# Gate and up products of the experts as three fp32r products of high and low parts

### What is the reference?

```python
def reference(x, ctx, ...):
    x = x + _L0_xattn_ref(_layernorm(x), ctx, ctx, ...)      # cross attention
    x = x + _L0_attn_ref(_layernorm(x), ...)                 # attention inside each token, and its feed-forward
    x = x + _L0_ffn_ref(_layernorm(x), ...)                  # router, experts, shared experts
    return x

def _L0_ffn_ref(x, gate_weight, bias, experts_gate_up, experts_down, ...):
    scores = jax.nn.sigmoid(xf @ gate_weight.T)              # 512 tokens x 32 experts
    ...                                                      # best 4 of 8 groups, then best 6 experts
    combine = zeros((T, E)).at[arange(T)[:, None], topk_idx].add(tw)
    def expert_step(acc, inp):
        gu, dn, c = inp
        g = xf @ gu[:I].T                                    # 512 -> 256
        u = xf @ gu[I:].T
        o = jax.nn.silu(g) * u @ dn.T                        # 256 -> 512
        return (acc + c[:, None] * o, None)
    routed, _ = jax.lax.scan(expert_step, zeros_like(xf), (experts_gate_up, experts_down, combine.T))
    shared_out = (silu(xf @ shared_gate_w.T) * (xf @ shared_up_w.T)) @ shared_down_w.T
    return (routed + shared_out).reshape(b, s, h)
```

### What was edited?

The gate and up weights are loaded to `gu_raw`. ScalarE rounds each block's weights (128x2048) to fp32r into `gu_hi`, three buffers; VectorE subtracts three quarters of that from the raw weights and GpSimd the last quarter, in place (`gu_lo` lies on `gu_raw`). ScalarE copies the transposed rows to `xT_hi`, and VectorE subtracts that from PSUM into `xT_lo`, two buffers. `gate_up` multiplies each of its four parts by `mm3`: high x high, high x low, low x high, instead of one float32 product. Splits of the weights run two (VectorE, GpSimd) or three (ScalarE) blocks ahead. `pick` is made by one comparison of 128x512 with broadcast operands instead of four of 128x128, into two buffers instead of six. Most unchanged lines are left out.

```diff
         def sem(name):
...
 
-        w_gu = sb("e_w_gu", [P, U, KD, 2 * I])
+        gu_raw = sb("e_gu_raw", [P, U, KD, 2 * I])
+        gu_lo = nc.alloc_sbuf_tensor_at("e_gu_lo", [P, U, KD, 2 * I], F32R, offset=nc.sbuf_base - 4 * U * KD * 2 * I)
+        gu_hi = sb("e_gu_hi", [P, 3, KD, 2 * I], F32R)
+        gu_hi_2 = nc.sbuf_base - 4 * KD * 2 * I
+        assert 4 * T * 4 <= 4 * KD * 2 * I
         w_dn = sb("e_w_dn", [P, U, I // P, D])
...
         rel = sb("e_rel", [P, U, TT])
-        pick = sb("e_pick", [P, U, TT, P], F32R)
+        pick = sb("e_pick", [P, 2, TT, P], F32R)
         facts = sb("e_facts", [P, U, TT, NF], F32R)
...
         xg = sb("e_xg", [P, U, D])
-        xT = sb("e_xT", [P, U, D])
+        xT_hi, xT_lo = (sb(f"e_xT_{n}", [P, 2, D], F32R) for n in ("hi", "lo"))
         mix, mix2 = sb("e_mix", [P, U * (D + 2 * I)]), sb("e_mix2", [P, 2 * U * I])
...
         turns_, nturn_f = sb("r_turns", [P, NBLK // U]), sb("r_nturn", [P, 1])
-        s_sg, s_t1, s_hid = sb("r_sg", [P, 2, T]), sb("r_t1", [P, 2, T]), sb("r_hid", [P, 2, 2, T])
+        s_sg, s_t1 = (nc.alloc_sbuf_tensor_at(f"r_{n}", [P, 2, T], F32, offset=gu_hi_2 + 8 * T * i) for i, n in enumerate(("sg", "t1")))
+        s_hid = sb("r_hid", [P, 2, 2, T])
         ps = ctx.enter_context(nc.psum_tensor("ps_e", [P, 8, 512], F32))
...
         far_done, row_out_done, share_done = sem("e_far_done"), sem("e_row_out_done"), sem("e_share_done")
-        xT_full, xT_done = sem("e_xT_full"), sem("e_xT_done")
+        xT_full, xT_hi_done, xT_lo_done = sem("e_xT_full"), sem("e_xT_hi_done"), sem("e_xT_lo_done")
+        gu_hi_done, gu_lo_done, gu_lo3_done = sem("e_gu_hi_done"), sem("e_gu_lo_done"), sem("e_gu_lo3_done")
         gu_full, sg_done, t1_done, hid_done = sem("e_gu_full"), sem("e_sg_done"), sem("e_t1_done"), sem("e_hid_done")
...
                     wait_turn(sp, gu_full, nth(i, r, plus=1 - U))
-                sp.dma_start(w_gu[:, r % U], a["w_gu"][e]).then_inc(gu_loaded[r % U], 16)
+                sp.dma_start(gu_raw[:, r % U], a["w_gu"][e]).then_inc(gu_loaded[r % U], 16)
 
             def down(i, r, first=False):
...
 
+            def split_low(i, r):
+                wait_turn(pool, gu_hi_done, nth(i, r, plus=1))
+                nc.gpsimd.tensor_tensor(gu_lo[:, r % U, 3], gu_raw[:, r % U, 3], f32(gu_hi[:, r % 3, 3]), ALU.subtract).then_inc(gu_lo3_done, 1)
+
             nc.gpsimd.memset(zero[:], 0.0).then_inc(zero_done, 1)
...
                                              in_=zero[:, 0], in_offset=None, compute_op=ALU.add).then_inc(added[i], 16)
+            for r in range(2):
+                split_low(0, r)
             pool.wait_ge(tables_done, 2)
             with pool.Fori(0, turns(pool)) as i:
...
                     gather(i, r + AHEAD)
+                    split_low(i, r + 2)
                     scatter(i, r)
...
                 e = owner(dve, j)
-                if not isinstance(i, int) or r >= U:
-                    dve.wait_ge(info_full, nth(i, r, plus=1 - U))
+                if not isinstance(i, int) or r >= 2:
+                    dve.wait_ge(info_full, nth(i, r, plus=-1))
                 nc.vector.tensor_tensor(rel[:, b], place[:, bass.ds(e, 1)].squeeze(1),
...
                 dve.wait_ge(rel_done, nth(i, r, plus=1))
-                for t in range(TT):
-                    ins = nc.vector.tensor_scalar(pick[:, b, t], slot[:, 0:P], rel[:, b, t:t + 1], None, ALU.is_equal)
-                ins.then_inc(pick_done, 1)
+                nc.vector.tensor_tensor(pick[:, r % 2], slot[:, 0:P].unsqueeze(1).to_broadcast([P, TT, P]),
+                                        rel[:, b].unsqueeze(2).to_broadcast([P, TT, P]), ALU.is_equal).then_inc(pick_done, 1)
+
+            def split_low(i, r):
+                dve.wait_ge(gu_hi_done, nth(i, r, plus=1))
+                nc.vector.tensor_tensor(gu_lo[:, r % U, 0:3], gu_raw[:, r % U, 0:3], f32(gu_hi[:, r % 3, 0:3]), ALU.subtract).then_inc(gu_lo_done, 1)
+
+            def turned_low(i, r):
+                dve.wait_ge(xT_hi_done, nth(i, r, plus=1))
+                nc.vector.tensor_tensor(xT_lo[:, r % 2], ps[:, XT], f32(xT_hi[:, r % 2]), ALU.subtract).then_inc(xT_lo_done, 1)
 
             def rows_in(i, r):
...
                 nc.vector.tensor_tensor(x2[:, t], ps[:, 4 + t], x2[:, t], ALU.add).then_inc(x2_done, 1)
+            for r in range(2):
+                split_low(0, r)
+                turned_low(0, r)
             hidden(0, 0)
...
             with dve.Fori(0, turns(dve)) as i:
...
                     rows_in(i, r + AHEAD)
+                    split_low(i, r + 2)
+                    turned_low(i, r + 2)
                     pick_slots(i, r + AHEAD + 1)
...
         def _(act):
             def turned(i, r):
                 act.wait_ge(xT_full, nth(i, r, plus=1))
-                nc.scalar.copy(xT[:, r % U], ps[:, XT]).then_inc(xT_done, 1)
+                if not isinstance(i, int) or r >= 2:
+                    act.wait_ge(gu_full, nth(i, r, plus=-1))
+                nc.scalar.copy(xT_hi[:, r % 2], ps[:, XT]).then_inc(xT_hi_done, 1)
+
+            def split_high(i, r):
+                act.wait_ge(gu_loaded[r % U], landed(i, r))
+                if not isinstance(i, int) or r >= 3:
+                    act.wait_ge(gu_full, nth(i, r, plus=-2))
+                nc.scalar.copy(gu_hi[:, r % 3], gu_raw[:, r % U]).then_inc(gu_hi_done, 1)
 
             def gates(i, r):
...
                 nc.scalar.activation(s_sg[:, n % 2], ps[:, 4 + 2 * (n % 2)], ACT.Sigmoid).then_inc(s_sg_done, 1)
+            for r in range(3):
+                if r == 2:
+                    act.wait_ge(s_hid_done, 4)
+                split_high(0, r)
             turned(0, 0)
...
                     hidden_turned(i, r)
+                    split_high(i, r + 3)
                     gates(i, r + 1)
...
                 for t in range(TT):
-                    ins = nc.tensor.matmul(ps[:, INFO, 0:NF], pick[:, b, t], facts[:, b, t], start=(t == 0), stop=(t == TT - 1))
+                    ins = nc.tensor.matmul(ps[:, INFO, 0:NF], pick[:, r % 2, t], facts[:, b, t], start=(t == 0), stop=(t == TT - 1))
                 ins.then_inc(info_full, 1)
...
             def turn(i, r):
...
                 if not isinstance(i, int) or r:
-                    pe.wait_ge(xT_done, nth(i, r))
+                    pe.wait_ge(xT_lo_done, nth(i, r))
                 for g in range(KD):
...
             def gate_up(i, r):
                 b = r % U
-                pe.wait_ge(gu_loaded[b], landed(i, r))
-                pe.wait_ge(xT_done, nth(i, r, plus=1))
+                pe.wait_ge(gu_lo3_done, nth(i, r, plus=1))
+                pe.wait_ge(gu_lo_done, nth(i, r, plus=1))
+                pe.wait_ge(xT_lo_done, nth(i, r, plus=1))
                 for g in range(KD):
-                    ins = nc.tensor.matmul(ps[:, GU], xT[:, b, P * g:P * g + P], w_gu[:, b, g], start=(g == 0), stop=(g == KD - 1))
+                    c = slice(P * g, P * g + P)
+                    ins = mm3(nc, ps[:, GU], xT_hi[:, r % 2, c], xT_lo[:, r % 2, c], gu_hi[:, r % 3, g], gu_lo[:, b, g],
+                              g == 0, g == KD - 1)
                 ins.then_inc(gu_full, 1)
...
             def turn_hidden(i, r):
```

### What did one profiled run look like?

How to read it: one execution, slowest core, us unless ns; L and a number is a source line. 1 busy time by engine, 2 the same in 40 slices (tenths; PEclk the granted TensorE clock), 3 DMA queues, 4 the chain that set the end, 5 groups by cost and what they waited for, 6 DMA issues and landing times. The chain is left out here.

```text
span 1598.5 us, 23726 instructions
## 1 busy us (share of the span) xinstructions
PE 1474.9 (92%) x8826; PEld 1188.6 (74%) x8826; DVE 849.6 (53%) x2171; ACT 556.0 (35%) x1035; POOL 589.4 (37%) x281
## 2 busy tenths in 40 slices
PE   3399999999999999999999999859998989999994
PEld 3389999989898998898998899735665645555552
DVE  6245455545467664458674458746811534444442
ACT  4033533434533534534534435312211103222231
POOL 5510501401544930635840626415600023434442
PEclk9699999999999999999999999979999899999997
DMA  2500201202200201300211300270001569999998
GB/s 107 202 8 21 70 7 46 78 7 85 92 8 21 76 34 68 115 3 6 97 34 47 109 27 1 112 283 1 1 1 35 221 246 306 336 334 334 343 337 288
DMA packets 58063, 181.67 MB, mean 114 GB/s; under 512 B 6130, under 2 KB 23026, under 8 KB 47860
## 3 DMA queue, kind: packets, MB, share of 16 engines
q1 hardware_dynamic: 47796, 156.28, 27.0%
q0 software_dynamic: 10176, 24.12, 6.2%
HBM read 158.36 MB, written 22.02 MB: 113 GB/s over the span
## 5 line engine op out<-in xcount | busy, mean ns | idle before, releaser
L65 PE MATMUL ps_x<-wkv_hi,c_hi 128*128 128x256 f32 (+1 forms) x832 | 241.8, 291 | 0.0
L67 PE MATMUL ps_x<-wkv_hi,c_lo 128*128 128x256 f32 (+1 forms) x832 | 234.9, 282 | 0.0
L66 PE MATMUL ps_x<-wkv_lo,c_hi 128*128 128x256 f32 (+1 forms) x832 | 234.8, 282 | 0.0
L65 PE MATMUL ps_x<-c_hi,wkv_hi 128*128 128x402 f32 x512 | 195.7, 382 | 36.0 <-POOL c_lo L415 36.0
L412 POOL TENSOR_TENSOR c_hi<-c_raw,ones 128x1608 fp32r<-128x1608 f32 x32 | 91.9, 2873 | 344.8 <-DMA c_raw<-ctxT 344.8
L841 DVE TENSOR_TENSOR pT<-ps_x,pT 128x512 fp32r<-128x512 f32 (+1 forms) x224 | 145.1, 648 | 135.1 <-ACT pT L711 132.5
L711 ACT CAST pT<-ps_x 128x512 fp32r<-128x512 f32 (+1 forms) x224 | 124.7, 557 | 180.3 <-PE ps_x L581 177.2
L67 PE MATMUL ps_x<-c_hi,wkv_lo 128*128 128x402 f32 x512 | 177.7, 347 | 0.0
L66 PE MATMUL ps_x<-c_lo,wkv_hi 128*128 128x402 f32 x512 | 177.4, 347 | 0.0
L65 PEld LDWEIGHTS ps_x<-wkv_hi,c_hi 128*128 128x128 f32 (+1 forms) x832 | 154.1, 185 | 17.1 <-issue 17.1
L692 ACT CAST vv<-ps_x 128x512 fp32r<-128x512 f32 (+1 forms) x112 | 62.1, 555 | 282.0 <-PE ps_x L67 282.0
(11 more groups left out here) (311 smaller groups left out, 2685.9 us busy)
## 6 DMA issues: line engine op xcount, KB each, us to landing
e_w_gu<-w_gu SPq DMA_DIRECT2D x49, 1024.0 KB
c_raw<-ctxT SPq DMA_DIRECT2D x32, 804.0 KB
e_w_dn<-w_dn SPq DMA_DIRECT2D x48, 512.0 KB, 5.7
x_tok<-slabs SPq DMA_DIRECT2D x13, 1024.0 KB, 4.8
spare<-slabs SPq DMA_DIRECT2D x8, 1024.0 KB, 8.2
qbd_dram<-qbd_all SPq DMA_DIRECT2D x2, 2048.0 KB
qbd<-qbd_dram SPq DMA_DIRECT2D x16, 256.0 KB
h_late<-slabs SPq DMA_DIRECT2D x4, 1024.0 KB, 15.7
```

Of the source, the lines that this page charges most:

```text
L65: nc.tensor.matmul(out, a_hi, b_hi, start=start, stop=False)
L66: nc.tensor.matmul(out, a_hi, b_lo, start=False, stop=False)
L67: return nc.tensor.matmul(out, a_lo, b_hi, start=False, stop=stop)
```

### How fast was the old version?

| what | value |
|---|---|
| median of 3 runs | 1602.88 us (1597.31 to 1603.54) |
| profiled execution, own time / span | 1600.43 us / 1598.5 us |
| TensorE, VectorE, ScalarE, GpSimd busy over the span | 92%, 53%, 35%, 37% |
| mean granted clock of TensorE, share of full | 0.967 |
| window from 1350 to 1550 us: TensorE busy in each 50 us | 50.0 us |
| ScalarE copy PSUM to SBUF, 128x512 (128x256), mean | 587 ns (378 ns) |
| GpSimd subtraction of SBUF tiles, 128x1608, mean | 2,873 ns |
| last gate and up product ends / last scatter is issued | 1573.4 us / 1576.7 us |

### What happened to the run time?

New time over old: 0.9928, so faster.

The changed kernel takes 1588.61 us (median of 5 runs, 1586.19 to 1592.35) against 1598.85 us before (median of 5, 1597.31 to 1603.54). The ratio is 0.9928, 95% interval 0.9904 to 0.9953: 0.7% faster. The profiled execution took 1592.35 us and spans 1590.5 us, 8.0 us less than before. The kernel before came out 4 us lower here than the 1602.88 us that the forecast starts from, so its gain of 11 us is what compares with the 10.2 us measured.

A forecast was written before the change was run, and what follows sets the result against it. The prediction took TensorE as the loop's bound before and VectorE's list, 5.75 us a block, after: 1603 - 20 (loop) + 9 (late start) = 1592 us, range 1579 to 1611.

The forecast's parts named there:

- 20 us gained in the loop: Loop of 42 blocks: 0.48 us less a block, after VectorE gives back part of TensorE's 28 us gain.
- 9 us lost at its start: Loop start: first gate and up product waits for GpSimd's first split, until about 1314 instead of 1305.05 us.
- TensorE's own time, forecast as 5.56 us a block: Loop: TensorE alone comes down by 0.67 us from 6.23 to 5.56 us a block, 28 us over 42 blocks.
- the 0.23 us forecast from those of 402 columns: Gate and up: fp32r products of 402 columns start 0.18 us apart, so ones of 512 about 0.23 us.
- the old product was taken at 3.60 us: Gate and up product before the change: holds 3.60 us of TensorE's 6.23 us block, against about 2.93 us after.
- 0.67: TensorE's gain in us a block from twelve fp32r products of about 2.93 us replacing the product of 3.60 us.
- VectorE's list takes 5.4 to 6.0 us, I take 5.75 us a block: Loop: VectorE's 4.9 us busy, plus waits of 0.4 to 1.0 us and some contention, sets 5.75 us a block.
- VectorE's busy time was forecast at 4.9 us a block: Loop: VectorE's busy time rises from 2.9 to 4.9 us with the subtractions, less 0.4 us for the single comparison.
- the split at 1.7 us: VectorE's subtraction for three quarters of a block's weights, 128x1536, adds about 1.7 us.
- some contention with GpSimd: Loop: an addition to VectorE's list beside its waits, given no size of its own.
- GpSimd (about 3.7 us) has room: Loop: GpSimd's work of about 3.7 us a block leaves it room.
- Counting nothing for the DMA engines: Loop: DMA engines already full (share 1.03), but six blocks load ahead and the last six loads go unused; 0 us.

### Why was the prediction right in its sum, and which of its terms were not?

The forecast was 1592 us, range 1579 to 1611: 20 us gained in the loop, 9 us lost at its start. Measured were 1588.6 us against 1598.85, a ratio of 0.9928 (0.9904 to 0.9953). The forecast started from 1602.88 us, so it was a gain of 11 us, and 10.2 us were measured. By the two traces, counted from the start of the expert stage, the loop gained 21.9 us, its start lost 10.3 us and the tail gave 0.5 us.

**The main cause.** Before the change TensorE's list set the time of a block of 128 tokens, 6.23 us: it had no pause, and GpSimd waited 3.3 us ahead of each scatter. The change shortened that list: four float32 products of 512 columns held 3.44 us from their start to that of the down product, twelve fp32r products hold 2.90 us. The block fell to 5.71 us, and 42 times 0.52 us is 21.8 us. Half of that was lost before the first block. What sets the 5.71 us is no longer TensorE but a ring of GpSimd and VectorE, 5.70 us long. From the end of GpSimd's subtraction it takes 1.62 us to the end of VectorE's, 1.47 us more to the end of GpSimd's scatter instruction, 0.30 us of gap, and 2.3 us for the gather and GpSimd's next subtraction. TensorE starts a block's products 0.05 us after that subtraction ends in all 40 blocks from the fourth on. With only 4 of the 12 products the same ring runs at the same 5.70 us. With either engine's subtraction cut to 64 columns besides, the blocks averaged 5.53 and 5.51 us. All three of these were single runs.

**TensorE's own time, forecast as 5.56 us a block, was about right, but two of its terms were off.** TensorE waits for GpSimd about 0.13 us in a block, hidden under overlapping records, which leaves about 5.6 us (an estimate from the changed kernel's trace). The fp32r products start 0.235 us apart, as the 0.23 us forecast from those of 402 columns. But the old product was taken at 3.60 us, with the last record's flow through the array, which already overlaps the next product; from start to start it was 3.44 us, and the new ones hold 2.90 us: 0.54 us less and not 0.67.

**"VectorE's list takes 5.4 to 6.0 us, I take 5.75 us a block" came near the 5.71 us, but not by that list.** VectorE's busy time was forecast at 4.9 us a block and came out at 4.8 (42.0 of 50 us), and the split at 1.7 us came out at 1.8. Yet VectorE still waits 0.63 us in a block for the look-up, and the hidden rows are ready 0.95 us before TensorE takes them. With the one comparison that makes `pick` split into four again, VectorE had 0.1 us more to do in a block, and the block stayed at 5.71 us; that test is weak, since the added work is small. The "some contention with GpSimd" of the forecast is what binds, and the forecast put no number on it. That 5.75 lies so near 5.70 was therefore partly luck.

**"GpSimd (about 3.7 us) has room" failed.** GpSimd is busy 4.6 us of a block, since its scatter instruction grew from 1.58 to 2.30 us beside VectorE's subtraction, and the rest of its 5.70 us is gaps in the ring. The table of the kernel before calls 2,873 ns for 128x1608 a subtraction; that is the multiplication that makes `c_hi`, and the subtraction that makes `c_lo` takes 3,655 ns. The one of 512 columns took 1.28 us.

How the two engines hold each other up can be read from the records. The page "SBUF — State Buffer" of the Trainium skill, in "SBUF: two separate sides", says that a VectorE operation with two inputs in SBUF and a GpSimd operation that reads SBUF take one pair of ports in turn, whoever starts first holding it for the whole instruction. The trace agrees where GpSimd's subtraction starts first: at 1401.57 us, until 1402.86; VectorE's, from 1402.62, takes 1.86 us, against 1.76 us where the two don't meet, and 2.52 us in the kernel of four products, where they overlap by more. For an instruction of 0.15 us on VectorE that took 1.68 us there, the trace agrees only in the ends (1377.52 us and GpSimd's at 1377.49): by its record VectorE's started 0.38 us ahead of GpSimd's.

**The late start was forecast at 9 us and measured at 10.3.** The first product came 8.6 us later, the look-up that opens the loop 10.3 us. The reason given, that GpSimd's first split stands behind its two adds of zero rows, is shown: with the split moved ahead of them alone, the kernel took 1581.45 us (ratio 0.9877), and TensorE's pause of 6.64 us was gone. With VectorE's first splits moved ahead instead, it took 1589.39 us, no better. The term left out is the clock: after the pause the granted clock is 0.50 (1317.8 to 1322.6 us), the lower of its two levels (1.2 and 2.4 GHz), and the first block's products start 0.43 us apart in place of 0.235, 2.3 us more for twelve. Before the change the first block ran at full clock, and the clock was 0.78 on average over the second one's products.

**Counting nothing for the DMA engines was right, with little room.** Their share was full before and after (1.03 and 1.05), yet they moved 338 GB/s before and 371 after in the same 50 us. So a full share at 338 GB/s wasn't a limit. In the changed kernel ScalarE never waits for weights in the loop, but the time from issue to landing of the gate and up weights rises from 9.4 us (1350 to 1400 us) to 12.9 us (1500 to 1550 us). With 4 products and either subtraction cut short it was about 20 us, ScalarE waited, and the last 17 blocks took 5.69 us. That points at the transfers as a bound near 5.7 us a block, which the six buffers hid in 42 blocks; no run varied the transfers alone.

**Open.** Whether the clock's return in the second block costs the change anything was seen only in single traces. What the full kernel of 12 products does without the ring wasn't tried: TensorE's list would allow about 5.6 us a block, the transfers perhaps no less than 5.7, so little is to be expected.

### What carries over to other kernels?

Cost a product by the distance from its start to the start of the next one, on both sides of the comparison, and never with the last record's flow on one side only. When work is added to an engine's list for a loop, look at where the first pieces stand in that list before the loop: here two subtractions behind a wait for a store ate 7 to 8 us of a gain of 22. An engine counted as busy all the time may still wait: look whether its work starts at a fixed distance behind another engine's end, block after block. Dividing elementwise work between VectorE and GpSimd is worth its full share only while their instructions do not meet in time.

### What did the runs show of the hardware?

A float32 product of 128x128 by 128x512 took 0.86 us of TensorE (3.44 us for four), three fp32r products of the same shape 0.70 us. A DMA share above 1 isn't proof of a full path: nearly the same share (1.03 and 1.05) came with 338 and with 371 GB/s. GpSimd's scatter instruction took 1.58 us before, 2.30 us in the changed kernel, 2.90 us with 4 products, and 1.59 us where VectorE's long subtraction was cut to 64 columns; with GpSimd's own subtraction cut instead it still took 2.54 us. In the changed kernel it ends 1.46 to 1.53 us after VectorE's subtraction in all but the last of 42 blocks; in the steady part with 4 products, where it starts 0.6 us earlier after GpSimd's subtraction, it also ends 1.46 us after VectorE's.
